# Softmax weights from a second score product, taken by key, in a one-layer language-model tower

## What was changed

`exps` leaves its exponentials in PSUM, and only the row sums are used. After eight heads the sums' logarithm is taken (with one correction step, log_sum + row_sum * exp(-log_sum) - 1), the row minimum is subtracted, and the result is turned to 16 rows, split in high and low, and put by DMA into rows 96 and 97 of the query stack; the key stack holds ones there. `score_by_key` then computes the scores again with the key on the partitions, shifted by those two rows; the diagonal tiles are masked on VectorE in place, and ScalarE's Exp writes the weights, already normalised. Scaling, reciprocals and transposes of the weights go. The weights have two buffers where they had one. In all five streams the order is another: scores 0 to 6 of block b + 1 are issued in the pass of block b, all weight products lie in the second half of the pass, and the output products, the layer norm and its turn are woven among them. Some small tiles share memory with others, x has one tile's buffer, and two PSUM tiles change places between users. The queries' two projections have a bank each, the root of the width enters before the power, and ScalarE's table is loaded once by hand.

```diff
+            nc.vector.memset(k_stack[STACK:P, :, :].bitcast(F32), 1.0)
+            nc.scalar.preload_act_table_set("natural_log_exp_and_others")
 ScalarE:
             def exps(b, h):
-                after_apart(act, tp_done, b, 3 * KV, 3 * c)
-                nc.scalar.activation(expo[:, g, 0:P], ps_s[:, h % 2, 0:P], ACT.Exp, ...)
-                nc.scalar.activation(expo[:, g, P:3 * P], ps_s[:, h % 2, S:2 * S], ACT.Exp, ...)
+                nc.scalar.activation(ps_s[:, h % 2, 0:P], ps_s[:, h % 2, 0:P], ACT.Exp, ...)
+                nc.scalar.activation(ps_s[:, h % 2, S:2 * S], ps_s[:, h % 2, S:2 * S], ACT.Exp, ...)
+            def log_sums(b, p):
+                after_apart(act, exp_ready, b, HEADS, 8 * p + 8)
+                nc.scalar.activation(log_sum[:, p, :], row_sum[...], ACT.Ln)
+                after_apart(act, log_part, b, 2, p + 1)
+                nc.scalar.activation(missed[:, p, :], log_sum[:, p, :], ACT.Exp, scale=-1.0)
+            def shift_hi(b, p):
+                nc.scalar.copy(shift_h[:, :], ps_turn[0:16, 0:P])
             def prob_out(b, c, j):
-                act.wait_ge(tp_done, b * (3 * KV) + 3 * c + j + 1)
-                nc.scalar.copy(dst.rearrange("p g q -> p (g q)"), ps_t[:, :])
+                act.wait_ge(masked, b * (3 * KV) + 3 * c + j + 1)
+                nc.scalar.activation(dst.rearrange("p g q -> p (g q)"), ps_t[:, :], ACT.Exp, scale=-1.0)
 GpSimd:
-            def normalise(b, c, p):
-                nc.gpsimd.tensor_tensor(pair, pair, scale.unsqueeze(3).broadcast_to([P, 2, 3, P]), ALU.mult)
+            def make_shift(b, p):
+                nc.gpsimd.tensor_tensor(shift[:, p, :], log_sum[:, p, :], row_min[...], ALU.subtract)
+                nc.gpsimd.tensor_tensor(missed[:, p, :], missed[:, p, :], row_sum[...], ALU.mult)
+                nc.gpsimd.tensor_tensor(shift[:, p, :], shift[:, p, :], missed[:, p, :], ALU.add)
+                nc.gpsimd.tensor_scalar_add(shift[:, p, :], shift[:, p, :], -1.0)
 VectorE:
-            def inverse(b, c, p):
-                nc.vector.reciprocal(row_inv[...], row_sum[...])
+            def shift_lo(b, p):
+                nc.vector.tensor_tensor(shift_l[:, :], ps_turn[0:16, 0:P], shift_h[:, :], ALU.subtract)
+            def mask_out(b, c, j):
+                if j < 2:
+                    tiles = ps_t[:, :].rearrange("p (g t q) -> p g t q", t=TT, q=P)[:, :, 0, :]
+                else:
+                    tiles = ps_t[:, :].rearrange("p (g q) -> p g q", q=P)
+                nc.vector.tensor_tensor(tiles, tiles, mask_t[...].broadcast_to(...), ALU.add)
 SyncE:
+            def stack_shift(b, p):
+                for row, part in ((STACK, shift_h), (STACK + 1, shift_l)):
+                    dst = q_stack[row:row + 1, 2 * p:2 * p + 2, :, :, :].rearrange("o c g t q -> o (c g t) q")
+                    sp.dma_start(dst.bitcast(F32), part[:, :].bitcast(F32))
             def stack_first(b, c):
-                after_apart(sp, s_done, b - 1, HEADS, GROUP * (c + 1))
+                after_apart(sp, tp_done, b - 1, 3 * KV, 3 * c + 3)
 TensorE:
-            def weight_turn(b, c, j):
-                pe.wait_ge(norm_ready, b * (HEADS // 2) + 2 * c + min(j, 1) + 1)
-                after(pe, prob_ready, b, 3 * KV, 3 * c + j)
-                for i in range(4):
-                    nc.tensor.transpose(ps_t[:, i * P:(i + 1) * P], expo[:, g, part * P:(part + 1) * P], ident[:, :])
+            def shift_turn(b, p):
+                nc.tensor.transpose(ps_turn[0:16, 0:P], shift[:, p, :], ident[:, :])
+            def score_by_key(b, c, j):
+                if j == 0:
+                    pe.wait_ge(shifted, b * n_shift + 32 * (c // 2 + 1))
+                after(pe, prob_ready, b, 3 * KV, 3 * c + j)
+                if j < 2:
+                    nc.tensor.matmul(ps_t[:, :], k_stack[0:SHIFTED, c, 0:P], q_stack[0:SHIFTED, c, 2 * j:2 * j + 2, :, :])
+                else:
+                    nc.tensor.matmul(ps_t[:, :], k_stack[0:SHIFTED, c, P:S], q_stack[0:SHIFTED, c, :, 1, :])
```

More of the change, by code:

```diff
@@ L133, in tower_kernel @@
         row_sum = sb("row_sum", [P, KV, GROUP, TT])
-        row_inv = sb("row_inv", [P, KV, GROUP, 2, TT])
+        log_sum = sb("log_sum", [P, 2, 16])
+        missed = sb("missed", [P, 2, 16])
+        shift = sb("shift", [P, 2, 16])
+        shift_h = sb("shift_h", [16, P], F32R)
+        shift_l = sb("shift_l", [16, P], F32R)
         ot_h = sb("ot_h", [P, KV, S], F32R)
@@ L201, in tower_kernel @@
         exp_ready = sem("exp_ready")
-        inv_ready = sem("inv_ready")
-        norm_ready = sem("norm_ready")
+        log_part = sem("log_part")
+        log_ready = sem("log_ready")
+        shift_part = sem("shift_part")
+        shift_ready = sem("shift_ready")
+        turned_shift = sem("turned_shift")
+        shifth_ready = sem("shifth_ready")
+        shiftl_ready = sem("shiftl_ready")
+        shifted = sem("shifted")
         tp_done = sem("tp_done")
+        masked = sem("masked")
         prob_ready = sem("prob_ready")
@@ L349, in iteration @@
                 fresh = more and not first(n)
+                if isinstance(b, int) and b == 0:
+                    load_piece(4)
+                if attn:
+                    stack_shift(b, 1)
+                if more:
+                    stack_first(n, 0)
+                    stack_last(n, 0)
+                if isinstance(b, int) and b == 0:
+                    load_piece(5)
+                if more:
+                    stack_first(n, 1)
+                    stack_last(n, 1)
+                    stack_first(n, 2)
+                if isinstance(n, int) and n == 0:
+                    load_piece(2)
+                if more:
+                    stack_last(n, 2)
+                if isinstance(n, int) and n == 0:
+                    load_piece(3)
+                if more:
+                    stack_first(n, 3)
+                    stack_last(n, 3)
                 if ffn:
@@ L353, in iteration @@
                 if more:
[L354 to L369, removed]
+                    stack_shift(n, 0)
             iteration(-1)
@@ L512, in e_hi @@
                 act.wait_ge(et_done, b + 1)
-                nc.scalar.copy(et_a[:, :], ps_turn[:, :][:, 0:S]).then_inc(eth_ready, 1)
+                nc.scalar.copy(et_a[:, :], ps_o[:, :][:, 0:S]).then_inc(eth_ready, 1)
             def e_hi_b(b):
@@ L517, in e_hi_b @@
                 act.wait_ge(et_done, b + 1)
-                nc.scalar.copy(et_b[0:120, :], ps_turn[:, :][0:120, S:2 * S]).then_inc(etb_ready, 1)
+                nc.scalar.copy(et_b[0:120, :], ps_o[:, :][0:120, S:2 * S]).then_inc(etb_ready, 1)
             def e_full(b):
@@ L522, in e_full @@
                 act.wait_ge(et_done, b + 1)
-                nc.scalar.copy(et[0:EA, :], ps_turn[:, :][0:EA, 0:S]).then_inc(etf_ready, 1)
+                nc.scalar.copy(et[0:EA, :], ps_o[:, :][0:EA, 0:S]).then_inc(etf_ready, 1)
             def e2_hi(b):
@@ L577, in o_hi @@
                 act.wait_ge(pv_done, b * KV + c + 1)
-                nc.scalar.copy(ot_h[:, c, :], (ps_turn[:, :], ps_o[:, :], ps_turn[:, :], ps_turn[:, :])[c][:, 0:S]).then_inc(oth_ready, 1)
+                nc.scalar.copy(ot_h[:, c, :], (ps_o[:, :], ps_turn[:, :], ps_turn[:, :], ps_turn[:, :])[c][:, 0:S]).then_inc(oth_ready, 1)
             def h1_out(b, t):
@@ L615, in iteration @@
                 fresh = more and not first(n)
[L616 to L619, removed]
                 if attn:
-                    exps(b, 0)
-                    exps(b, 1)
+                    exps(b, 6)
                 if ffn:
                     x_hi(f, 1)
-                if fresh:
-                    e_full(n)
-                if ffn:
                     square(f, 0, 0)
                 if attn:
-                    exps(b, 2)
+                    exps(b, 7)
                 if ffn:
@@ L633, in iteration @@
                 if attn:
-                    exps(b, 3)
-                if isinstance(n, int) and n == 0:
-                    split(0)
+                    log_sums(b, 0)
+                if fresh:
+                    e_full(n)
                 if attn:
-                    prob_out(b, 0, 0)
-                    prob_out(b, 0, 1)
+                    exps(b, 8)
+                    exps(b, 9)
                 if fresh:
@@ L643, in iteration @@
                 if attn:
[L644 to L673, removed]
+                    shift_hi(b, 0)
                     exps(b, 10)
@@ L677, in iteration @@
                     split(2)
+                if ffn:
+                    square(f, 1, 0)
+                if attn:
+                    exps(b, 12)
+                if isinstance(n, int) and n == 0:
+                    split(0)
+                if ffn:
+                    ut_hi(f, 0, 0)
+                if attn:
+                    exps(b, 13)
+                if ffn:
+                    square(f, 1, 1)
+                    ut_hi(f, 0, 1)
+                if isinstance(b, int) and b == 0:
```

(199 more changed lines are left out.)

376 lines of the change are left out of this document (181 added, 195 removed).

## The computation

```python
h = (emb[x] @ W + b) * sqrt(512)
n = layernorm(h)
q, k, v = heads(n @ Wq), heads(n @ Wk), heads(n @ Wv)   # k, v repeated over 4 heads
scores = einsum('bhqd,bhkd->bhqk', q, k) / sqrt(32)
scores = where(j > i, -inf, scores)
w = softmax(scores, axis=-1)
h = h + merge(einsum('bhqk,bhkd->bhqd', w, v)) @ Wo
n = layernorm(h)
vecs = einsum('arh,bsh->bsar', A, n)             # 64 arrows of 16
routes = one_hot(top_k(norm(vecs), 4)).sum() / 4
v = einsum('bsa,bsar->bsr', routes, vecs)
h = h + n @ Wt + bias + einsum('bsa,ajr,bsr->bsj', routes, B, v)
```

## Where the time went without the edit

| what | value |
|---|---|
| time, median of 3 runs | 959.54 us (958.36 to 960.89) |
| the profiled execution: its own time, span | 959.66 us, 957.9 us |
| TensorE busy | 893.4 us (93%) |
| VectorE busy | 612.3 us (64%) |
| ScalarE busy | 507.7 us (53%) |
| GpSimd busy | 385.3 us (40%), of it 188.2 us in the scaling by the inverse sums |
| mean granted TensorE clock | 0.973 |
| chain that ended last, by engine | PE 74%; DVE 13%; ACT 5%; issue 5%; POOL 2%; DMA 1% |
| a stacking DMA of queries, issue to landing | 2.3 us |

### One profiled run, no edit

One profiled execution on the slowest core, in us unless ns is written; L12 is line 12 of the kernel. 1 busy time (PEld: TensorE's weight loads), 2 busy tenths in 40 slices (PEclk: granted clock), 3 DMA queues, 4 the chain that ended last, 5 costly groups with the idle time before them and its releaser, 6 DMA issues.

```text
span 957.9 us, 19730 instructions
## 1 busy us (share of the span) xinstructions
PE 893.4 (93%) x5508; PEld 709.2 (74%) x5508; DVE 612.3 (64%) x1890; ACT 507.7 (53%) x1628; POOL 385.3 (40%) x399
## 2 busy tenths in 40 slices
PE   4579999999999999999999999999999999999998
PEld 2457777777777777777777777777777777777766
DVE  2456848567484856748485674848567484856643
ACT  2566645646454564645466464546646454654621
POOL 3124444434444443444444344444434444443512
PEclk9558999999999999999999999999999999999999
DMA  5535022030302103040210304021030402103000
GB/s 180 124 107 143 2 63 48 18 90 11 89 8 64 44 19 88 11 96 0 66 41 23 84 11 96 0 66 41 23 84 11 96 0 66 41 16 92 13 12 22
DMA packets 29227, 50.54 MB, mean 53 GB/s; under 512 B 7672, under 2 KB 14840, under 8 KB 29204
## 3 DMA queue, kind: packets, MB, share of 16 engines
q1 hardware_dynamic: 28116, 48.95, 19.8%
q0 software_dynamic: 1088, 1.31, 0.9%
HBM read 9.60 MB, written 8.39 MB: 19 GB/s over the span
## 4 chain that ended last, share of the span: by engine, by line
PE 74%; DVE 13%; ACT 5%; issue 5%; POOL 2%; DMA 1%; ACTq 0%; DVEq 0%; SPq 0%; POOLq 0%
PE ps_acc L1221 19%; PE ps_vec L1180 14%; PE ps_t L1104 8%; PE ps_s L1095 6%; PE ps_vec L1146 6%; PE ps_acc L1192 5%; PE ps_turn L1123 4%; DVE e_scaled L763 2%; DVE shared_a L848 2%; PE ps_o L1160 2%; DVE route L843 1%; ACT work L560 1%; PE ps_o L1123 1%; ACT work L558 1%; DVE shared_a L818 1%
## 5 line engine op out<-in xcount | busy, mean ns | idle before, releaser
L430 POOL TENSOR_TENSOR work<-work,row_inv 128x768 f32<-128x768 f32 x128 | 188.2, 1470 | 238.4 <-DVE row_inv L798 238.3
L569 ACT COPY work<-ps_t 128x512 f32<-128x512 f32 x192 | 113.7, 592 | 179.6 <-PE ps_t L1104 179.6
L558 ACT ACTIVATE work<-ps_s,row_min 128x128 f32<-128x128 f32 x256 | 95.9, 375 | 61.8 <-DVE row_min L791 33.4
L1104 PE MATMUL ps_t<-ident,work 128*128 128x128 f32 x768 | 120.1, 280 | 5.8 <-ACT work L569 4.6
L452 POOL TENSOR_TENSOR shared_a<-route,v_sum 128x1024 f32<-128x1024 f32 x32 | 62.0, 1936 | 157.4 <-DVE v_sum L855 157.4
L560 ACT ACTIVATE work<-ps_s,row_min 128x256 f32<-128x256 f32 x256 | 122.7, 479 | 0.0
L791 DVE CUSTOM_DVE_ANT_0 ps_s<-ps_s,mask 128x256 f32<-128x256 f32 x256 | 119.0, 465 | 0.0
L1095 PE MATMUL ps_s<-k_stack,q_stack 96*128 96x256 f32 x512 | 110.4, 309 | 8.3 <-ACT work L560 4.8
L788 DVE CUSTOM_DVE_ANT_0 ps_s<-ps_s,mask 128x128 f32<-128x128 f32 x256 | 77.1, 301 | 59.3 <-PE ps_s L1095 54.3
L1095 PEld LDWEIGHTS ps_s<-k_stack,q_stack 96*128 96x128 f32 x512 | 86.9, 197 | 37.2 <-ACT work L560 21.4
L1180 PE MATMUL ps_vec<-at_h,xt_h 128*128 128x512 f32 x256 | 108.0, 422 | 5.2 <-DVE shared_a L848 4.0
(11 more groups left out here) (147 smaller groups left out, 1959.2 us busy)
## 6 DMA issues: line engine op xcount, KB each, us to landing
q_stack<-q_h SPq DMA_DIRECT2D x128, 128.0 KB, 2.3
q_stack<-q_l SPq DMA_DIRECT2D x64, 128.0 KB, 2.3
out<-shared_a SPq DMA_DIRECT2D x32, 256.0 KB, 2.0
k_stack<-k_h SPq DMA_DIRECT2D x128, 32.0 KB, 1.8
shared_a<-a_t SPq DMA_DIRECT2D x2, 1024.0 KB, 7.3
k_stack<-k_l SPq DMA_DIRECT2D x64, 32.0 KB, 1.8
shared_a<-b_t SPq DMA_DIRECT2D x2, 1024.0 KB, 6.8
work<-w_q SPq DMA_DIRECT2D x4, 256.0 KB, 3.7
```

The lines of the kernel that those rows point to most:

```text
L430: nc.gpsimd.tensor_tensor(pair, pair, scale.unsqueeze(3).broadcast_to([P, 2, 3, P]), ALU.mult).then_inc(norm_ready, 1)
L558: nc.scalar.activation(expo[:, g, 0:P], ps_s[:, h % 2, 0:P], ACT.Exp, scale=-1.0, bias=row_min[:, c, g, 0:1], accum_out=row_sum[:, c, g, 0:1])
L569: nc.scalar.copy(dst.rearrange("p g q -> p (g q)"), ps_t[:, :]).then_inc(prob_ready, 1)
L1104: mm = nc.tensor.transpose(ps_t[:, i * P:(i + 1) * P], expo[:, g, part * P:(part + 1) * P], ident[:, :])
```

## A guess before measuring

TensorE was taken to set the pace, busy 53.2 of 55 us. 40 us saved on transposes less 6 for the shift's turns, with waits gained and lost balancing, gave 960 - 34 = 926 us, between 898 and 956.

## Measured

Run time went down by 4.5%.

| | before | changed |
|---|---|---|
| time, median | 959.2 us (958.36 to 960.89, 4 runs) | 916.29 us (914.38 to 917.48, 4 runs) |
| the profiled execution: span | 957.9 us | 915.7 us |
| TensorE busy | 893.4 us | 858.8 us |
| span without a matmul on TensorE | 64.5 us | 56.9 us |

The ratio is 0.9549, with a 95% interval of 0.9525 to 0.9572: 43 us less. Of the 42.2 us by which the two profiled spans differ, 34.6 are busy time of TensorE (893.4 - 858.8) and 7.6 are time in which it stood still (64.5 - 56.9).

A forecast was written before the change was run, and what follows sets the result against it.

The forecast's parts named there:

- TensorE's work: Weight transposes on TensorE: each four replaced by one 512-column product, 0.21 us saved, 40 us; net 34 after the shift's turns.
- the new turns of the shift: TensorE, two small new turns a block: take back about 0.2 us each, 6 us in all.
- GpSimd loses its scaling (188 us), which lay beside the path: GpSimd's scaling of the weights: its 188 us go, but it lay beside the path, so no gain was counted.
- the sum's 6 us for the waits that may go: Waits ahead of the value products, 19.7 us: part may go with the other order, counted as 6 us.
- as much lost: Waits on the single ps_t buffer, whose round of product, mask and Exp takes 1.7 us and hand-overs: about 6 us lost.
- The strongest way to the other side: Twelve ps_t rounds a block and the shift's chain fall behind TensorE's order: 0.4 us each, 77 us, some 1000 us; slower 0.17.

The follow-up runs named there:

- The two parts together in the old order: Kernel before with 512-column products in place of the weight transposes and GpSimd's scaling cut to one column, no shift or mask addition: 903.09 us, ratio 0.9406.

## Looking back

### Why the prediction was right, and which of its steps were not

The forecast was 926 us, between 898 and 956, and faster with 0.77; the kernel takes 916.3 us, 43 less than before.

- The main cause of the measured gain is TensorE's work, as forecast. The prediction took 192 groups of four fp32 transposes at 0.44 us against products of 512 columns at 0.23, 40 us, less 6 us for the new turns of the shift, 34 in all. In the traces TensorE's busy time falls by 34.6 of the 42.2 us by which the spans differ. With the products alone put into the old kernel it falls by 38.2 us; the time falls by 29 there (931.4 us), since TensorE waits 9 us of it again behind VectorE. The turn of the shift was over-sized a little: 0.12 us in the trace, where 0.2 was put.
- The step that failed is "GpSimd loses its scaling (188 us), which lay beside the path", and with it the sum's 6 us for the waits that may go. With the scaling alone cut down to one column, in the old order and with the old transposes, the kernel took 933.8 us, 27 less than before. TensorE had waited for the scaling itself only 1.1 us. What the scaling held up was VectorE: its `route` of 64 elements (which marks the arrows that a token takes) took 0.572 us on average and 0.195 with the scaling cut, and the two `e_scaled` operations (the embedding times its inverse deviation) 1.18 us and 0.55 each. In one block, at 433.3 and 443.4 us, route and e_scaled ended within 0.1 us of the GpSimd operations beside them. Behind e_scaled stood the split of u, the input of the feed-forward's last product, and behind that TensorE, 1.4 us a block. The Trainium skill, "SBUF — State Buffer", section "Who interferes with whom", says that GpSimd and VectorE share one pair of SBUF ports as an exclusive lock, held for a whole instruction, which `tensor_scalar` can ask for. The ends that fall together (433.34 and 433.29 us) agree; the multiplication that reads PSUM and is not slowed (1.22 us) agrees too. No run here tried the lock by itself.
- The waits were therefore sized wrongly: the prediction balanced 6 us gained against as much lost. In the steady stretch from 120 to 780 us TensorE's waits fall from 21.2 to 9.1 us; over the whole span its idle time falls by 7.6, since it stands still some 5 us longer in the first 120 us (39.3 against 34.3). That is the difference between 34 us forecast from the work and 43 measured, to about 1 us.
- That the forecast came within 10 us is in part luck. Kernel by kernel, the products bring 29 us of time where 40 were put, the end of the scaling 27 in the old order where 6 were put for all waits, and the rest of the change takes back 13 where 12 were put. The first two errors partly cancel.
- Whether the end of the scaling or the new order took the waits away cannot be split, for either does it. With a load like the scaling put back into the changed kernel it took 925.2 us, only 7 to 9 more. In the old order the scaling cost 27. The changed kernel's order keeps TensorE clear of VectorE's delays rather than ending them: its e_scaled, now one `tensor_tensor`, still takes mostly 1.64 us where its shortest is 0.45. What this new form of e_scaled is worth by itself was not tested.
- The two parts together in the old order, with neither shift nor mask, took 903.1 us. So 13 of the 57 us that were to be had are given back. In the two traces this is 7.7 us more busy time of TensorE, about 4 of them the shift's turns (32 x 0.12), and 5.7 us more idle time, of which 4.2 lie in the first 120 us, where the scores wait longer for ScalarE's exponentials (10.2 against 4.9 us). The mask is a small part: cut to one column it gives 911.8 us, 4 to 6 less, but from the first result to the last only 1.7 us less, and the rest came with a higher granted clock in the first 120 us (0.82 against 0.79), which is not shown to be the mask's doing. What is left was not tracked to a cause.
- The strongest way to the other side, that the rounds of product, mask and Exp on one buffer would stall TensorE at every turn, did not happen. TensorE waited for ps_t 5.4 us in all, 4.8 of them in the first 120 us, and 5.7 in the kernel before. With the product issued twice the time rose by 32 of 44 us, so TensorE sets the pace for the most part.

### What to carry to other kernels

Where TensorE is the bound, cost each replaced piece by the distance between starts, and count the late start that it leaves the next matmul: here 40 us were counted so, TensorE's busy time fell by 38, and the time by 29 until the waits behind VectorE went too. But do not call an engine beside the path because its own chain is idle: look whether operations of its neighbour end with its own. Here the sign was a small VectorE operation between SBUF tiles, beside a busy GpSimd, whose mean time was several times its shortest (1.18 against 0.29 us). When two remedies meet the same wait, test each alone and both together before their gains are added.

### What was not expected of the hardware

- VectorE's `route` of 128x64 elements takes 0.195 us alone and up to 1.14 us in the kernel before (0.98 in the case shown, beside a GpSimd operation of 1.47 us); the operations that read or write PSUM kept their times, and so did MATCH_REPLACE8 between SBUF tiles (0.21 us).
- Four fp32 transposes hold TensorE 0.35 us and delay the next start by 0.09, and one turn of the shift (128x16) costs 0.12 in all, while a product of 512 columns with fp32r operands costs 0.23 among its like.
- The granted clock of the first 120 us differs between executions that do nearly the same work there: 0.79 in the changed kernel, 0.82 with the mask cut to one column, 0.84 with 12 more products a block. With the mask cut, the same 4964 matmuls kept TensorE busy 852.0 us in place of 858.8. No run shows what raised it.
